# A gated recurrence of 1,024 steps: the bias moves from the sigmoid into the matmul banks

## The edit

`sigmoid` loses its `bias=` operand. Instead the bias is cut into three parts and added to the banks by three passes of 128 columns with an identity as weights, for each chunk once in a block of 16 steps, ahead of the products of `x` of the steps with `k == 3`. The warm-up on TensorE has 85 passes instead of 40 and uses the identity, which GpSimd builds. The first block's products go by weight part, each part waiting for its own split. The last block of `y` is stored in two transfers (15 steps, 1 step), and the additions ahead of them are cut to match. `BEFORE`, which places the padding memsets, is 29 instead of 31.

```diff
-    WARM_UP = 40
+    WARM_UP = 85
-    REFILL, EDGE, BEFORE, DVE_STEP, LATE, MOST = 128, 63, 31, 18, (4, 5, 6, 7, 8), 6
+    REFILL, EDGE, BEFORE, DVE_STEP, LATE, MOST = 128, 63, 29, 18, (4, 5, 6, 7, 8), 6
...
+            def add_bias(parity, j):
+                for a in range(PARTS):
+                    pe.matmul(bank[parity][j][:, 0:SET], ident[:], upper(bias_s[:, a, j:j + 1]).broadcast_to([P, SET]),
+                              start=False, stop=False, skip_group_check=True)
...
-            pe.wait_ge(x_split, BLK)
+            pe.wait_ge(x0_split, 1)
             for j in chunks:
-                pe.wait_ge(w_split["z"], j + 1)
-                for k in chunks:
-                    multiply_input(0, j, k)
+                pe.wait_ge(w_rests, j + 1)
+                for w in range(PARTS):
+                    if w == PARTS - 1:
+                        pe.wait_ge(w_split["z"], j + 1)
+                    for k in chunks:
+                        mm = multiply_input(0, j, k, w)
+                mm.then_inc(in_mm, CH)
+                if j == 0:
+                    pe.wait_ge(bias_split, 1)
+                add_bias(0, j)
...
-                        multiply_input(1 - parity, j, k)
+                        if k == CH - 1:
+                            add_bias(1 - parity, j)
+                        for w in range(PARTS):
+                            mm = multiply_input(1 - parity, j, k, w)
+                        mm.then_inc(in_mm, 1)
...
-                nc.scalar.activation(gate_pairs(slot, j)[:, 1::2], gate_sum(slot, j), ACT.Sigmoid,
-                                     bias=bias_s[:, j:j + 1]).then_inc(gated[j], 1)
+                nc.scalar.activation(gate_pairs(slot, j)[:, 1::2], gate_sum(slot, j), ACT.Sigmoid)\
+                    .then_inc(gated[j], 1)
...
+                    ends = (BLK - 1, BLK) if last and parity else (BLK,)
+                    for first, end in zip((0,) + ends, ends):
+                        sp.wait_ge(summed_y, t_blk + BLK + end)
+                        sp.dma_start(y[:, (t_blk + first) * COLS:(t_blk + end) * COLS].rearrange("p (t c) -> p t c", c=COLS),
+                                     ybuf[:, parity, first:end]).then_inc(stored_y[parity], 16)
```

More of the change, by code:

```diff
@@ L80, in cond_resid_kernel @@
         w_third = {m: sb(f"w{m}_third", [P, CH, CH * P], bf16) for m in "zh"}
-        bias_s = sb("bias_s", [P, CH], fp32)
+        bias_s = sb("bias_s", [P, PARTS, CH], fp32)
         alpha_s = sb("alpha_s", [P, CH], fp32)
         leak = sb("leak", [P, COLS], fp32)
-        warm = sb("warm", [P, P], bf16)
+        ident = sb("ident", [P, P], bf16)
         xpart = sb("xpart", [P, 2, PARTS, BLK, COLS], fp32)
@@ L99, in cond_resid_kernel @@
         stored_y = [sem(f"stored_y{i}") for i in range(2)]
-        warm_ready = sem("warm_ready")
+        zeroed = sem("zeroed")
+        ident_ready = sem("ident_ready")
+        bias_rest = sem("bias_rest")
+        bias_split = sem("bias_split")
         w_rests = sem("w_rests")
@@ L106, in cond_resid_kernel @@
         x_split = sem("x_split")
+        x0_rest = sem("x0_rest")
+        x0_split = sem("x0_split")
         in_mm = sem("in_mm")
@@ L178, in emit @@
                         load_x(t_blk + 2 * BLK, parity)
-                    sp.wait_ge(summed_y, t_blk + 2 * BLK)
-                    sp.dma_start(y[:, x_steps(t_blk)].rearrange("p (t c) -> p t c", c=COLS), ybuf[:, parity])\
-                        .then_inc(stored_y[parity], 16)
+                    ends = (BLK - 1, BLK) if last and parity else (BLK,)
[3 more added lines that the diff above has]
+                                     ybuf[:, parity, first:end]).then_inc(stored_y[parity], 16)
             bodies(emit)
             for parity in range(2):
-                sp.wait_ge(stored_y[parity], 16 * (1 + BODIES))
+                sp.wait_ge(stored_y[parity], 16 * (1 + BODIES + parity))
         @block.gpsimd
         def _(pool):
-            pool.memset(warm[:], 1.0).then_inc(warm_ready, 1)
+            pool.memset(ident[:], 0.0).then_inc(zeroed, 1)
             pool.memset(leak[:], 0.0).then_inc(leak_link, 1)
@@ L196, in _ @@
             pool.memset(ybuf[:, 0, 1], 0.0).then_inc(summed_y, BLK)
+            pool.wait_ge(zeroed, 1)
+            pool.affine_select(out=ident[:], in_=ident[:], compare_op=ALU.not_equal, fill=1.0, base=0,
+                               pattern=[[-1, P]], channel_multiplier=1).then_inc(ident_ready, 1)
             pool.wait_ge(loaded_c, 48)
+            pool.tensor_tensor(bias_s[:, 1], bias_s[:, 0], upper(bias_s[:, 0]), ALU.subtract).then_inc(bias_rest, 1)
+            pool.wait_ge(bias_rest, 1)
+            pool.tensor_tensor(bias_s[:, 2], bias_s[:, 1], upper(bias_s[:, 1]), ALU.subtract).then_inc(bias_split, 1)
             pool.wait_ge(leak_link, 1)
@@ L227, in _, with add_y @@
                     if a == 2:
-                        pool.wait_ge(x_rest, BLK + PIECE * (k + 1))
+                        pool.wait_ge(x_rest, PIECE * (k + 1))
                     split_x(lambda a: xpart[:, 1, a, :, cols(k)], a, PIECE)
[L232 to L237, removed]
+            def add_y(parity, first, end):
+                at = slice(parity * BLK + first, parity * BLK + end)
+                pool.tensor_tensor(ybuf[:, parity, first:end, :], zu[:, at, :, 0], hist[:, at, 0, :],
+                                   ALU.add).then_inc(summed_y, end - first)
             SPLITS = {4: (1, 0), 5: (1, 1), 6: (1, 2), 8: (1, 3), 9: (2, 0), 10: (2, 1), 12: (2, 2), 13: (2, 3)}
@@ L251, in emit @@
                             pool.wait_ge(h_full[j], now + 1)
-                    elif splits or r == PIECE - 1:
+                    elif splits or r == PIECE - 1 or last and s_body == BODY - 2:
                         pool.wait_ge(leaked, now + 2)
@@ L260, in emit @@
                         if a == 2:
-                            pool.wait_ge(x_rest, now - s + 2 * BLK + PIECE * (piece + 1))
+                            pool.wait_ge(x_rest, now - s + BLK + PIECE * (piece + 1))
                         steps = slice(piece * PIECE, (piece + 1) * PIECE)
@@ L268, in emit @@
                             pool.wait_ge(stored_y[parity], dmas + 16)
-                        add_y(parity, q)
+                        add_y(parity, s if last and s_body == BODY - 1 else s + 1 - PIECE, s + 1)
+                    elif last and s_body == BODY - 2:
+                        add_y(parity, s + 2 - PIECE, s + 1)
             bodies(emit)
@@ L275, in _, with multiply_input @@
         def _(pe):
[L276 to L283, removed]
+            def multiply_input(parity, j, k, w):
+                for a in range(PARTS):
+                    mm = pe.matmul(bank[parity][j][:, 0:SET], w_block("z", w, j, k),
+                                   upper(xpart[:, parity, a, :, cols(k)]),
+                                   start=(k == w == a == 0), stop=False, skip_group_check=True)
+                return mm
+            def add_bias(parity, j):
+                for a in range(PARTS):
+                    pe.matmul(bank[parity][j][:, 0:SET], ident[:], upper(bias_s[:, a, j:j + 1]).broadcast_to([P, SET]),
+                              start=False, stop=False, skip_group_check=True)
             def multiply_state(slot, j, k, w):
@@ L292, in _ @@
             pe.wait_ge(aux_clear, 2 * CH)
-            pe.wait_ge(warm_ready, 1)
+            pe.wait_ge(ident_ready, 1)
             for _ in range(WARM_UP):
-                pe.matmul(bank[1][0][:, 0:P], warm[:], warm[:], start=True, stop=True, skip_group_check=True)
+                pe.matmul(bank[1][0][:, 0:P], ident[:], ident[:], start=True, stop=True, skip_group_check=True)
             def fill(parity, at, width):
-                pe.matmul(bank[parity][0][:, at:at + width], warm[:], warm[:, 0:width],
+                pe.matmul(bank[parity][0][:, at:at + width], ident[:], ident[:, 0:width],
                           start=False, stop=False, skip_group_check=True)
-            pe.wait_ge(x_split, BLK)
+            pe.wait_ge(x0_split, 1)
             for j in chunks:
-                pe.wait_ge(w_split["z"], j + 1)
-                for k in chunks:
-                    multiply_input(0, j, k)
+                pe.wait_ge(w_rests, j + 1)
[8 more added lines that the diff above has]
+                add_bias(0, j)
             def first_step():
@@ L347, in emit @@
                         if now < CH:
-                            pe.wait_ge(x_split, BLK + PIECE * (k + 1))
+                            pe.wait_ge(x_split, PIECE * (k + 1))
                         elif s == 0:
-                            pe.wait_ge(x_split, now + 2 * BLK)
-                        multiply_input(1 - parity, j, k)
+                            pe.wait_ge(x_split, now + BLK)
+                        if k == CH - 1:
[3 more added lines that the diff above has]
+                        mm.then_inc(in_mm, 1)
                     elif now < T - 1:
@@ L368, in _ @@
```

(6 more changed lines are left out.)

## What the kernel has to compute

```python
leak = 1.0 - alpha
def step(h, z_t):
    gate = jax.nn.sigmoid(h @ Wh.T + z_t @ Wz.T + b)
    h_new = jnp.tanh(h * leak + gate * z_t)
    return (h_new, h_new)
_, hs = jax.lax.scan(step, h_t, jnp.swapaxes(z, 0, 1))   # h_t = cond_1024, z = x
return x + jnp.swapaxes(hs, 0, 1)                        # x: 8 x 1024 x 512, fp32
```

## The kernel as it stood

| what | value |
|---|---|
| time, median of 3 runs | 2322.47 us (2322.29 to 2323.14) |
| the profiled execution: its own time, its span | 2326.39 us, 2324.5 us |
| busy: PE, DVE, ACT, POOL | 88%, 89%, 56%, 14% of the span |
| chain that ended last, by engine | DVE 46%, PE 37%, ACT 11%, issue 5% |
| chain, by line | L287 (state passes) 37%, L492 (mix) 20% and 7%, L482 (sum) 12%, L386 (sigmoid) 11% |
| TensorE's granted clock, 20 us to 2300 us | 1.00 |

### Its profile

The page is one execution under the profiler, slowest core; times in us unless marked ns, Lnnn a source line. Parts: engine busy times, 40 slices in busy tenths (PEclk is TensorE's granted clock), DMA queues, the critical chain, the costliest instruction groups (busy, mean ns, idle before and its releaser), DMA issues.

```text
span 2324.5 us, 154486 instructions
## 1 busy us (share of the span) xinstructions
PE 2047.5 (88%) x62639; PEld 1948.3 (84%) x62639; DVE 2079.8 (89%) x17708; ACT 1303.0 (56%) x8449; POOL 329.2 (14%) x780
## 2 busy tenths in 40 slices
PE   8888888888888888888888888888888888888888
PEld 8888888888888888888888888888888888888887
DVE  8888888888898888898888898888888888888888
ACT  4555555555555555555555555555555555555555
POOL 3111111111111111111111111111111111111110
PEclk9999999999999999999999999999999999999999
DMA  2000000000000000000000000000000000000000
GB/s 62 13 23 13 22 22 14 22 13 22 23 13 23 22 14 22 14 22 22 14 22 13 23 22 13 23 21 14 22 14 22 22 13 22 13 22 22 13 18 13
DMA packets 20732, 45.55 MB, mean 20 GB/s; under 512 B 2608, under 2 KB 2608, under 8 KB 20016
## 3 DMA queue, kind: packets, MB, share of 16 engines
q1 hardware_dynamic: 19584, 35.66, 4.8%
q10 hardware_dynamic: 432, 0.02, 0.0%
HBM read 18.89 MB, written 16.78 MB: 15 GB/s over the span
## 4 chain that ended last, share of the span: by engine, by line
DVE 46%; PE 37%; ACT 11%; issue 5%; DMA 0%; POOLq 0%; DVEq 0%
PE bank L287 37%; DVE bank L492 20%; DVE bank L482 12%; ACT bank L386 11%; DVE arg_s L492 7%; DVE hist L448 4%; DVE hist L454 3%; PE bank L280 0%; DMA wz_whole<-wz_dram 0%; DVE xpart L443 0%; DVE wz_rest L426 0%; DVE wz_third L431 0%; POOLq L66 0%; ACT hist L392 0%; POOLq L251 0%
## 5 line engine op out<-in xcount | busy, mean ns | idle before, releaser
L287 PE MATMUL bank<-hist,wh_whole 128*128 128x24 bf16 x16384 | 1361.6, 175 | 269.3 <-DVE hist L454 269.2
L287 PEld LDWEIGHTS bank<-hist,wh_whole 128*128 128x128 bf16 x16384 | 1258.7, 97 | 368.2 <-DVE hist L454 368.0
L386 ACT ACTIVATE bank<-bank,bias_s 128x8 f32<-128x8 f32 x4096 | 831.5, 240 | 944.9 <-DVE bank L482 944.8
L287 PE MATMUL bank<-hist,wh_rest 128*128 128x24 bf16 x16384 | 1346.4, 173 | 0.0
L287 PE MATMUL bank<-hist,wh_third 128*128 128x24 bf16 x16384 | 1346.3, 173 | 0.0
L287 PEld LDWEIGHTS bank<-hist,wh_rest 128*128 128x128 bf16 x16384 | 1267.7, 97 | 0.0
L287 PEld LDWEIGHTS bank<-hist,wh_third 128*128 128x128 bf16 x16384 | 1238.0, 96 | 0.0
L482 DVE TENSOR_REDUCE bank<-bank 128x8 f32<-128x24 f32 x4096 | 700.9, 185 | 236.7 <-PE bank L287 236.5
L454 DVE TENSOR_TENSOR hist<-hist 128x8 f32<-128x8 f32 x4092 | 608.0, 159 | 0.0
L448 DVE TENSOR_TENSOR hist<-hist 128x8 f32<-128x8 f32 x4092 | 584.5, 164 | 0.0
L492 DVE TENSOR_TENSOR_SCAN bank<-bank,zu 128x16 f32<-128x16 f32 x3072 | 539.0, 195 | 0.0
(11 more groups left out here) (27 smaller groups left out, 684.8 us busy)
## 6 DMA issues: line engine op xcount, KB each, us to landing
xpart<-x_dram SPq DMA_DIRECT2D x64, 256.0 KB, 2.9
y_dram<-ybuf SPq DMA_DIRECT2D x64, 256.0 KB, 2.0
wz_whole<-wz_dram SPq DMA_DIRECT2D x4, 256.0 KB, 4.5
wh_whole<-wh_dram SPq DMA_DIRECT2D x4, 256.0 KB, 6.3
alpha_s<-alpha_dram ACTq DMA_DIRECT2D x1, 2.0 KB, 3.4
hist<-h_dram ACTq DMA_DIRECT2D x1, 16.0 KB, 4.0
bias_s<-bias_dram ACTq DMA_DIRECT2D x1, 2.0 KB, 4.6
```

The source lines that it names most:

```text
L287: return pe.matmul(part_sets(slot, j), w_block("h", w, j, k), upper(hist[:, (slot - 1) % BODY, :, cols(k)]), start=False, stop=False, skip ...
L386: nc.scalar.activation(gate_pairs(slot, j)[:, 1::2], gate_sum(slot, j), ACT.Sigmoid, bias=bias_s[:, j:j + 1]).then_inc(gated[j], 1)
```

## A guess before measuring

The prediction took every step as one latency chain (state passes, sum, sigmoid, mix, tanh, cuts, next passes). 2322.5 - 102 - 1 = 2219 us, stated as 2224 because VectorE may bind earlier; range 2200 to 2272 us.

## Timing with the edit

Faster: a run takes 4.7% less time than it did.

| what | before | after |
|---|---|---|
| time, median | 2322.38 us (2321.26 to 2323.14, 4 runs) | 2212.45 us (2210.69 to 2212.96, 4 runs) |
| ratio after / before, 95% interval | | 0.9526 (0.9509 to 0.9542) |
| profiled execution: its own time, its span | 2326.39 us, 2324.5 us | 2210.69 us, 2208.7 us |
| busy: PE, DVE, ACT | 88%, 89%, 56% | 94%, 89%, 54% |

The kernel is 4.7% faster, 109.9 us by the medians. Between the first sums of step 1 and of step 1,023 (the second step and the last) the traces show 20.36 to 2319.83 us before and 20.26 to 2205.03 us after: 2.2500 and 2.1377 us a step over 1,022 steps, a gain of 0.1123 us a step or 114.7 us. The prologue gave 0.1 us, and what follows the last first sum fell from 4.62 to 3.71 us, so 0.9 us. The sum, 115.7 us, is the difference of the two spans.

A forecast was written before the change was run, and what follows sets the result against it.

The forecast's parts named there:

- The sigmoid will come to the tanh's 0.18 us, 0.06 less: On ScalarE, each sigmoid without its bias operand would take about 0.18 us instead of 0.24, like the same-shaped tanh.
- The step shortens by 0.10 us, 102 us in all: The third part, ahead of the next passes, could start 0.10 to 0.12 us earlier; 0.10 taken over 1,023 steps, 102 us.
- The first chunk's sigmoid gives 0.06 of it, and the last chunk's counts again: First sigmoid brings its mix, tanh and cut 0.06 us forward; the last mix, with the third part behind, follows the last sigmoid.
- The identity passes hide in TensorE's idle time, 0.26 us of which will be left: Three added passes every fourth step take 0.17 us, hidden in TensorE's weight-load idle of 0.36 us, 0.26 after the gain.
- Prologue and store give 1 to 2 us: Outside the steps, the changed prologue and shorter last store should give 1 to 2 us; the sum takes 1.
- Something on VectorE may bind earlier, so 2224 rather than 2219 us: On VectorE, the order of the mixes or the moved padding may limit the gain, so 2224 instead of 2219 us.
- Strongest other way: Sigmoid stays at 0.24 us, 768 identity passes show at 0.055 us each, 42 us, near 2365 us; no separate chance given.

## Afterwards

### Why the prediction was right

The forecast was 2224 us (2200 to 2272), and 2212.45 us was measured. The cause is the one it named: the sigmoid's bias operand lengthened a latency that every step waits for. The kernel before with the operand alone left out, so with no bias and no identity passes, took 2215.18 us against 2322.14 us, 107.0 of the 109.9 us. Giving all four sigmoids an operand of zeros in the changed kernel took it back to 2322.08 us.

Point by point:

- *The sigmoid will come to the tanh's 0.18 us, 0.06 less.* Too small a term: it came to 0.162 us from 0.240, so 0.078 less. The tanh (0.177 us) turned out to be an upper bound, not the value; it differs from the sigmoid in its function and in writing SBUF instead of a bank, and which of the two makes the difference was not tried. The Trainium skill, in "ScalarE: Activation LUTs", section "What ACT_TABLE_LOAD costs", puts each `[128,1]` pointer operand, as the bias was, at about 93 ns. The trace shows 78, and the measurement decides.
- *The step shortens by 0.10 us, 102 us in all.* It shortened by 0.112 in the two profiled executions, 114.7 us over the steps, and by 0.107 by the medians. The third part of the new state, which releases the next step's passes, started 0.11 us earlier behind the step's first sum (1.08 us instead of 1.19). That 0.10 came so close is in part luck, as the next point shows.
- *The first chunk's sigmoid gives 0.06 of it, and the last chunk's counts again.* Half right. The first cut came 0.08 us earlier, not 0.06, and the third part moved up behind it by 0.03, not by the 0.04 that the 0.10 leaves: two errors that partly cancel. The last one does count: with an operand of zeros given back in the changed kernel to the last chunk's sigmoid alone, the time was 2295.61 us. But the prediction left out the middle ones, and they count too: with the operand given back to the second and third alone, the time was 2274.52 us, 62.1 above the changed kernel, because the first tanh stands behind them in ScalarE's order and started 0.72 us behind the step's first sum instead of 0.65. And the shares don't add: lengthening the first alone cost 81.3 us, the last alone 83.2, the middle two 62.1, 226.6 together, where all at once cost 109.6. The other way round, shortening the first alone while the other three stay long gave 25.8 us, and shortening all but the first, or all but the last, gave 28.3 and 26.5. The paths through the four sigmoids lie within hundredths of a microsecond of each other, so most of the gain needs all of them short.
- *The identity passes hide in TensorE's idle time, 0.26 us of which will be left.* It was so. The weight loads' idle ahead of a plain step's first pass is 0.26 us after, three identity passes take about 0.16, some 0.09 is left in the steps with them, and steps with and without them are equally long within 4 ns.
- *Prologue and store give 1 to 2 us.* 1.0 us in the two profiled executions: 0.9 at the end, and only 0.1 in the prologue. With the longer warm-up TensorE's granted clock averaged 1.00 over the first 20 us instead of 0.91, but in the chain of waits the first products come at 8.47 us instead of 7.43, behind the warm-up, and the first step's passes at 17.26 us against 17.27.
- *Something on VectorE may bind earlier, so 2224 rather than 2219 us.* No such limit shows, as the steps gained more than the 0.10 us taken; that allowance of 5 us was wrong in sign.
- *Strongest other way: the sigmoid stays at 0.24 us and the identity passes show, near 2365 us.* Neither happened.

What stays open is small: of the two kernels without the operand, the changed one is 2.7 us faster by the medians than the kernel before without any bias. About 0.8 us of that lies at the two ends (one profiled execution of each); the other 2 us lie in the steps, and are about as large as the difference between two chips with the same kernel (1.7 us). If they are real, which of the remaining edits makes them was not tried.

### What to carry to other kernels

In a loop whose steps are one latency chain across engines, look for operands of the instructions on the chain that could be folded into work of an engine that waits: here 768 extra passes in idle time bought 78 ns on every sigmoid. ScalarE's busy share of 56% was no evidence against that; the duration of one instruction on the chain counts. Where several chunks run staggered, judge such a change by making it for all of them: taking the operand from the first chunk's sigmoid alone gave 25.8 us where all four give 109.6.

### What the runs showed of the hardware

A `[128,1]` bias operand costs a small ACTIVATE (ScalarE's instruction that applies a function) 78 ns (162 to 240 ns at 8 columns, bank to bank), whether it holds biases or zeros. The Trainium skill, "ScalarE: Activation LUTs", section "What ACT_TABLE_LOAD costs", gives 186 ns plus 0.833 ns a column for an ACTIVATE with immediates, that is without such operands; for 8 columns an estimate from that is 193 ns. The trace shows 162 for the sigmoid into a bank, and 177 for the tanh from a bank into SBUF, so both are shorter than that, and the measurement decides.

The chain of waits can change its look without a longer step: TensorE's share of the chain rose from 37% to 54%, because in the steps with identity passes only some 0.09 us of TensorE's idle is left, which is not listed as a wait, and the chain runs back through TensorE's own work. Those steps are as long as the others (2.137 us against 2.136 to 2.140).
